# Attention's output kept as f16 halves and turned by DMA, and a deeper second layernorm, in a graph attention and mixture of experts layer

**Profiler page.** How to read it: one execution, slowest core, us unless ns; L and a number is a source line. 1 busy time by engine, 2 the same in 40 slices (tenths; PEclk the granted TensorE clock), 3 DMA queues, 4 the chain that set the end, 5 groups by cost and what they waited for, 6 DMA issues and landing times. The chain is left out here.

```text
span 2377.6 us, 63082 instructions
## 1 busy us (share of the span) xinstructions
PE 2109.2 (89%) x23837; PEld 1718.9 (72%) x23838; DVE 1920.0 (81%) x4444; ACT 1769.1 (74%) x2572; POOL 725.4 (31%) x614
## 2 busy tenths in 40 slices
PE   3959999999999999999999999999999956517993
PEld 2636888888888888888888888888878844416882
DVE  4638999999999999999999999999999938573444
ACT  2447989898998989898998989898998843403441
POOL 3002223232322223232222323222232339105771
PEclk9978999999999999999999999999999979558997
DMA  5772233323333333332333233332332145405666
GB/s 138 177 211 64 77 97 82 99 80 86 97 84 91 83 90 85 96 91 75 99 82 98 79 87 97 84 91 79 95 83 53 29 165 182 121 0 112 152 147 212
DMA packets 190092, 240.82 MB, mean 101 GB/s; under 512 B 78752, under 2 KB 146080, under 8 KB 189600
## 3 DMA queue, kind: packets, MB, share of 16 engines
q1 hardware_dynamic: 177488, 207.87, 32.8%
q0 software_dynamic: 8832, 26.22, 3.7%
q10 hardware_dynamic: 3536, 3.41, 0.4%
HBM read 141.09 MB, written 29.49 MB: 72 GB/s over the span
## 5 line engine op out<-in xcount | busy, mean ns | idle before, releaser
L648 ACT ACTIVATE prob<-scores 128x768 f32<-128x768 f32 (+1 forms) x832 | 726.4, 873 | 41.3 <-PE scores L721 26.1
L719 PE MATMUL scores<-Q,K 128*128 128x256 f16 x2704 | 737.9, 273 | 0.2 <-ACT prob_hl L650 0.2
L720 PE MATMUL scores<-Q,K 128*128 128x256 f16 x2704 | 737.6, 273 | 0.0
L650 ACT ACTIVATE prob_hl<-scores 128x768 f16<-128x768 f32 (+1 forms) x832 | 730.0, 877 | 0.0
L562 DVE TENSOR_TENSOR prob_hl<-prob,prob_hl 128x768 f16<-128x768 f32 (+1 forms) x624 | 651.9, 1045 | 59.9 <-ACT prob_hl L650 59.9
L735 PE MATMUL outp<-V,prob_hl 128*128 128x129 f16 x5408 | 586.8, 222 | 3.8 <-DVE prob_hl L562 2.1
L737 PE MATMUL outp<-V,prob_hl 128*128 128x65 f16 x5408 | 563.9, 194 | 0.0
L549 DVE CUSTOM_DVE_ANT_0 ring<-ring,mask 128x512 f32<-128x512 f32 (+1 forms) x784 | 499.0, 672 | 64.2 <-PE ring L698 58.0
L735 PEld LDWEIGHTS outp<-V,prob_hl 128*128 128x128 f16 x5408 | 487.9, 97 | 39.2 <-POOL prob_hl L516 9.5
L698 PE MATMUL ring<-K,Q 128*128 128x512 f16 (+1 forms) x1456 | 476.9, 370 | 39.2 <-ACTq L665 24.5
L737 PEld LDWEIGHTS outp<-V,prob_hl 128*128 128x128 f16 x5408 | 483.2, 98 | 7.1
(11 more groups left out here) (181 smaller groups left out, 1960.0 us busy)
## 6 DMA issues: line engine op xcount, KB each, us to landing
K<-K SPq DMA_DIRECT2D x104, 416.0 KB, 4.0
stage<-in_adj SPq DMA_DIRECT2D x97, 416.0 KB, 3.3
stage<-in_adj_t SPq DMA_DIRECT2D x97, 416.0 KB, 4.3
stage<-in_we POOLq DMA_DIRECT2D x16, 512.0 KB, 5.1
q_dram<-qk SPq DMA_DIRECT2D x52, 128.0 KB, 2.4
K<-qk SPq DMA_DIRECT2D x52, 128.0 KB, 2.5
Q<-q_dram SPq DMA_DIRECT2D x104, 64.0 KB, 3.3
att_dram<-att SPq DMA_DIRECT2D x52, 128.0 KB, 2.2
```

Source lines behind the costliest of these rows:

```text
L648: a.activation(prob[:, g % 2, 0:cols], scores[:, g % 2, 0:cols], ACT.Exp)
L650: a.activation(prob_hl[:, g % 2, HI, 0:cols], scores[:, g % 2, 0:cols], ACT.Exp).then_inc(probs_done, 1)
L719: pe.matmul(o, K[:, h, t * P:(t + 1) * P], Q[:, parity, h, :], start=True, stop=False)
L720: pe.matmul(o, K2[:, u, t * P:(t + 1) * P], Q2[:, u, :], start=False, stop=False)
```

**Timings so far.**

| what | value |
|---|---|
| time, median of three (lowest, highest) | 2380.64 us (2380.31, 2381.4) |
| the profiled execution: its time, its span | 2379.3 us, 2377.6 us |
| busy share: TensorE, VectorE, ScalarE, GpSimd | 89%, 81%, 74%, 31% |
| attention's last VectorE instruction | ends at 1923 us |
| split of the expert weights on GpSimd | 1951 to 2032 us |
| projection of attention's output: first LO half on VectorE | 1934 us |
| last logit taken out of the gate | 2082 us |
| transposing DMA of a 256 KB chunk in the gate: issue to landing | 3.1 us median |

**Task.**

```python
x = x + gnn(layernorm(x), adj, Wks, Wqs, Wvs, Wo)      # masked softmax attention over all nodes
x = x + ffn(layernorm(x), ...)                         # top-2 of 8 experts

# gnn
atts = einsum('hqk,hmk->hqm', queries, keys) / 8 - 1e16 * (1 - adj)
return einsum('hqm,hmk,hko->qo', softmax(atts), values, Wo)
# ffn
gate = softmax(relu(x @ gw1 + gb1) @ gw2 + gb2)        # top 2, softmax of the two
out += combine[:, e:e+1] * (gelu(x @ we1[e] + be1[e]) @ we2[e] + be2[e])   # for each expert e
```

**Patch.** In `attend` GpSimd writes attention's output as two f16 halves, which takes two operations more per step, and SyncE stores them with two DMAs. In `mix` the split, the transposes and their copies are gone: transposing DMAs bring `att_dram` straight into the layout of the projection, six chunks ahead. The small loads move to ScalarE's queue, x comes in three pieces, and GpSimd starts on the expert weights when 16 of 26 tiles are projected. The second layernorm has four buffers of halves instead of two and is prepared four chunks ahead; its loops and those of `project` are written out.

```diff
@@ attend, GpSimd, end of a step
-                    g.wait_ge(stored, (s - u) * 8 + 16)
-                    g.tensor_tensor(o[:, :, 0:DK], o[:, :, 0:DK], o[:, :, DK + 1:VW], ALU.add).then_inc(att_sum, 1)
-                    g.wait_ge(att_sum, s + 1)
+                    g.tensor_tensor(o[:, :, 0:DK], o[:, :, 0:DK], o[:, :, DK + 1:VW], ALU.add).then_inc(out_chain, 1)
+                    g.wait_ge(out_chain, s * 3 + 1)
                     g.wait_ge(inv_done, s + 1)
-                    g.tensor_tensor(att[:, :, u * DK:(u + 1) * DK], o[:, :, 0:DK],
-                                    inv[:, u, :].unsqueeze(2).to_broadcast([P, 2, DK]), ALU.mult).then_inc(att_done, 1)
+                    g.wait_ge(stored, (s - u) * 16 + 32)
+                    over_dims = inv[:, u, :].unsqueeze(2).to_broadcast([P, 2, DK])
+                    g.tensor_tensor(att[:, HI, :, u * DK:(u + 1) * DK], o[:, :, 0:DK], over_dims, ALU.mult).then_inc(out_chain, 1)
+                    g.tensor_tensor(o[:, :, DK + 1:VW], o[:, :, 0:DK], over_dims, ALU.mult).then_inc(out_chain, 1)
+                    g.wait_ge(out_chain, s * 3 + 3)
+                    g.tensor_tensor(att[:, LO, :, u * DK:(u + 1) * DK], o[:, :, DK + 1:VW],
+                                    att[:, HI, :, u * DK:(u + 1) * DK], ALU.subtract).then_inc(att_done, 1)
@@ mix, SyncE
-            with sp.Fori(1, CHUNKS) as c:
-                for u in range(2):
-                    sp.wait_ge(att_lo, c * 2 + u - 1)
-                    sp.dma_start(att[:, u, :], att_dram[c, :, u, :]).then_inc(att_in[u], 16)
+            for c in range(CHUNKS):
+                if c >= TURNED:
+                    sp.wait_ge(proj_done, 2 * (c - TURNED) + 2)
+                sp.dma_start_transpose(attT_in[:, c % TURNED], att_dram[c].rearrange("t p a d -> (t p) (a d)")).then_inc(att_in[c % TURNED], 16)
@@ mix, GpSimd
-            g.wait_ge(x_in, 16)
+            g.wait_ge(proj_done, 16)
             for u in range(2):
                 g.dma_start(stage1[:, u], we1[u]).then_inc(stage_in[u], 16)
@@ mix, VectorE
-            for t in range(2):
-                att_low(t, t)
-            with v.Fori(0, CHUNKS - 1) as c:
-                for u in range(2):
-                    att_low(c * 2 + u + 2, u)
-                    add_projection(c * 2 + u, u)
+            for (first, end), loaded in zip(X_LOADS, x_in):
+                v.wait_ge(loaded, 16)
+                for t in range(2 * first, 2 * end):
+                    v.wait_ge(proj_done, t + 1)
+                    v.tensor_tensor(x1[:, t, :], proj[:, t % 2, 0:D], x1[:, t, :], ALU.add).then_inc(x1_done, 1)
+                    v.wait_ge(x1_done, t + 1)
+                    v.bn_stats(stats[:, t, :], x1[:, t, :]).then_inc(norm["stats"], 1)
...
-            over_ahead(v, (lambda c, i: normal.centre(v, c, i), lambda c, i: normal.low(v, c, i)), relu_low)
+            over_ahead(v, (lambda c, i: normal.centre(v, c, i), lambda c, i: normal.low(v, c, i)), relu_low, ROWS)
@@ mix, ScalarE: no att_high, no copy_att_turned
-            att_high(0, 0)
-            over_tiles(a, project_tile)
-            copy_att_turned(TILES - 1, 1)
+            a.dma_start(tables[:, :], table_values).then_inc(tables_in, 16)
...
@@ mix, TensorE: no transposes
-                pe.wait_ge(att_t, t + 1)
+            for t in range(TILES):
+                c, u = divmod(t, 2)
+                pe.wait_ge(att_in[c % TURNED], 16 * (c // TURNED + 1))
+                if t >= 2:
+                    pe.wait_ge(x1_done, t - 1)
                 for n, (ap, wp, k) in enumerate((ap, wp, k) for k in range(AT) for ap, wp in TERMS):
```

More of the change, by code:

```diff
@@ L60 @@
 LOADS = ((0, 5), (5, 10), (10, CHUNKS))
+X_LOADS = ((0, 3), (3, 8), (8, CHUNKS))
+TURNED = 6
+ROWS = 4
 GROUPS = [4, 3, 3, 3, 3, 3, 3, 4]
@@ L81, in by_twos @@
 def by_twos(eng, body):
-    with eng.Fori(0, CHUNKS // 2) as two:
+    for two in range(CHUNKS // 2):
         for i in range(2):
@@ L88, with __init__ @@
 class Normalise:
-    def __init__(self, sems, turned_in, src, stats, xT, half, small, rows_stored=None):
+    def __init__(self, sems, turned_in, src, stats, xT, half, small, landings=16):
         self.s, self.turned_in, self.src, self.stats, self.xT = sems, turned_in, src, stats, xT
@@ L96, in __init__ @@
         self.moments, self.std, self.rstd, self.work = small
-        self.rows_stored = rows_stored
+        self.landings, self.buffers = landings, len(turned_in)
     def moments_of(self, v, loaded):
@@ L102, in moments_of @@
             v.wait_ge(sem, 16)
-            with v.Fori(first, end) as c:
+            for c in range(first, end):
                 for u in range(2):
@@ L147, in high @@
     def high(self, a, c, i):
+        r = c % self.buffers
         a.wait_ge(self.s["xn"], c * 2 + 2)
[L149 to L152, removed]
+        a.wait_ge(self.turned_in[r], self.landings * (c // self.buffers + 1))
+        a.activation(self.xh[:, r], self.xn[:, i], ACT.Copy).then_inc(self.s["xh"], 1)
@@ L154, in low @@
     def low(self, v, c, i):
+        r = c % self.buffers
         v.wait_ge(self.s["xh"], c + 1)
-        v.tensor_tensor(self.xl[:, i], self.xn[:, i], self.xh[:, i], ALU.subtract).then_inc(self.s["xl"], 1)
+        v.tensor_tensor(self.xl[:, r], self.xn[:, i], self.xh[:, r], ALU.subtract).then_inc(self.s["xl"], 1)
     def turn(self, sp, c, i):
+        r = c % self.buffers
         sp.wait_ge(self.s["xl"], c + 3)
         sp.dma_start_transpose(self.xT[:, bass.ds(c * 2, 2)].rearrange("p t a k n -> p (t a k) n"),
-                               self.rows[:, i].rearrange("p u a d -> p (u a d)")).then_inc(self.turned_in[i], 16)
+                               self.rows[:, r].rearrange("p u a d -> p (u a d)")).then_inc(self.turned_in[r], 16)
@@ L163, in begin, with wait_all @@
     def begin(self, sp):
-        for i in range(2):
-            sp.sem_inc(self.turned_in[i], 16)
+        for turned in self.turned_in:
+            sp.sem_inc(turned, self.landings)
     def wait_turned(self, pe, c, i):
-        pe.wait_ge(self.turned_in[i], (c - i) * 8 + 32)
+        pe.wait_ge(self.turned_in[c % self.buffers], self.landings * (c // self.buffers + 2))
+    def wait_all(self, engine):
+        for r, turned in enumerate(self.turned_in):
+            engine.wait_ge(turned, self.landings * (1 + len(range(r, CHUNKS, self.buffers))))
@@ L171, with over_ahead @@
 TURNS = (CHUNKS - 3) // 2
 assert TURNS + 3 == H and all(2 * (2 * two + 4) * H >= TILES * (two + 1) for two in range(TURNS))
-def over_ahead(eng, prepare, use):
-    def whole(c, i):
+def over_ahead(eng, prepare, use, ahead=2):
+    for c in range(ahead):
         for part in prepare:
[L179 to L188, removed]
+            part(c, c % 2)
+    for c in range(CHUNKS):
+        n = c + ahead
+        use(c, c % 2, [lambda part=part: part(n, n % 2) for part in prepare] if n < CHUNKS else [])
@@ L265, in _ @@
                 normal.turn(sp, c, c)
-            with sp.Fori(0, TURNS) as two:
+            for two in range(TURNS):
                 for i in range(2):
@@ L388, in attend @@
         out_sb = sb("out_sb", [P, 2, 2, VW], F32)
-        att = sb("att", [P, 2, 2 * DK], F32)
+        att = sb("att", [P, 2, 2, 2 * DK], F16)
         inv = sb("inv", [P, 2, 2], F32)
@@ L411, in attend @@
         lo_done, pool_lo_done = sem("lo_done"), sem("pool_lo_done")
-        out_copied, inv_done, att_done, att_sum, stored = (sem("out_copied"), sem("inv_done"), sem("att_done"),
-                                                           sem("att_sum"), sem("stored"))
+        out_copied, inv_done, att_done, out_chain, stored = (sem("out_copied"), sem("inv_done"), sem("att_done"),
+                                                           sem("out_chain"), sem("stored"))
         block = ctx.enter_context(nc.Block())
@@ L500, in pair_of_steps @@
                 sp.wait_ge(att_done, step + 4)
-                sp.dma_start(att_dram[c, :, :, bass.ds(pair * 2 * DK, 2 * DK)], att[:, :, :]).then_inc(stored, 16)
-            sp.sem_inc(stored, 16)
+                for part in (HI, LO):
+                    sp.dma_start(att_dram[c, :, :, part, bass.ds(pair * 2 * DK, 2 * DK)].rearrange("t p d -> p t d"),
+                                 att[:, part, :, :]).then_inc(stored, 16)
+            sp.sem_inc(stored, 32)
             over_pairs(sp, pair_of_steps)
-            sp.wait_ge(stored, 16 + 16 * CHUNKS * PAIRS)
+            sp.wait_ge(stored, 32 + 32 * CHUNKS * PAIRS)
             sp.wait_ge(stage_in, 32 * ((CHUNKS - 1) * H + 1))
@@ L828, in mix @@
         hid_hl = sb("hid_hl", [P, 2, 2, MT * C], F16)
-        att = hid[:, 0, :].rearrange("p (u n) -> p u n", u=2)
-        att_hl = hid_hl[:, 0, :, :].rearrange("p a n -> p (a n)").rearrange("p (u a n) -> p u a n", u=2, a=2)
         attT = sb("attT", [P, 2, 2 * AT * P], F16)
-        assert MT * C == 2 * AT * P
         relu = sb("relu", [P, 2, P], F32)
@@ L842, in mix @@
```

(97 more changed lines are left out.)

**Outcome.** Slower: a run takes 3.6% more time than it did.

The changed kernel takes 2468.81 us (2464.47 to 2472.18) against 2381.02 us: a ratio of 1.0365, 95% interval 1.0352 to 1.0378. It is slower by 88 us.

What follows compares the result with a forecast made beforehand. The prediction took attention, chained through GpSimd, to hold most of the span. It summed 2380.6 + 57 (attention) - 22 (last part) = 2416 us; likeliest 2414, range 2365 to 2450 us, slower at 0.74.

Steps and rivals of the forecast that it cites:

- this chain: In attention, GpSimd copies out, adds and scales sums before making group 1's low half; TensorE takes it 0.05 us later, no slack.
- my estimate is 0.75 us per step: In attention, two added GpSimd operations of about 0.40 us each, and a wait between them, delay group 1's low half.
- I put the loss at 0.55 us a step: In attention, the net loss per step after what TensorE gives back; 104 steps give 57 us slower.
- 57 were forecast: Attention's total loss in us: 0.55 us a step over 104 steps.
- The give-back: In attention, TensorE regains little later, since its VectorE waits, 0.9 us a step, lie mostly ahead of group 1.
- 22 us forecast as gained: Net gain of the last part: projection 42 us sooner, less 20 us given back in layernorm and gate.
- 42 forecast: The projection, without split, transposes and copies, ends near 1987 us, 42 us sooner.
- the 2 us a tile: Estimated time of each projection tile once the split, transposes and copies are gone.
- The giving back: VectorE operations slowed beside GpSimd's expert-weight split leave the projection but return in layernorm and gate, costing 20 us.
- its term of 20 us: Size allowed for the layernorm and gate falling into GpSimd's time on the expert weights.

**Why the prediction was right in its direction and wrong in its size.**

The main cause. The kernel is 88 us slower because each of attention's 104 steps became 0.87 us longer: GpSimd's two added operations, and a wait moved with them, stand in front of the low half of group 1, for which TensorE waits. The prediction named this chain, with no slack between GpSimd's half and TensorE's use of it, and that held. Put alone into the kernel before, the two operations and the moved wait made it 91.5 us slower (2471.4 us); moved behind the low half of group 1 in the changed kernel, with all their work kept and GpSimd's loop written out, they cost 70 us less (2398.4 us). TensorE's weight loads wait 118.5 us for that half in the changed kernel, against 8.3 us before.

The step that failed is the size of this delay: "my estimate is 0.75 us per step" and "I put the loss at 0.55 us a step". The chain grew by 1.04 us a step and a step by 0.87 us, so attention lost 89 us where 57 were forecast. Two terms were too small or missing. The two added operations take 0.84 us from start to start and not 0.75: the second scaling starts 0.36 us after the HI half, with no wait between them, but the LO half, which waits for the scaling, 0.48 us after it. And the way from the add to the next operation, which was not in the estimate, grew by 0.19 us: the add itself takes 0.04 us longer, and the gap behind it, into which the wait for the earlier stores was moved, is 0.23 us instead of 0.08. The wait by itself does not explain that gap: with GpSimd's loop written out and the same waits in it, it was 0.08 us. What in the looped form costs it, no run separates.

The give-back was sized nearly right in us, 0.2 forecast and 0.17 measured, but in the two runs it goes with the delay: with one operation more in the kernel before 0.32 us in the chain cost 0.28 us a step, with two 1.04 us cost 0.87, about 85% in both.

A second effect was not forecast. GpSimd's late low half of group 1 also runs into VectorE's low half of group 2: in 85 of 97 steps of the changed kernel that one took over 1.2 us, 1.37 in the mean and up to 1.7, where the kernel before shows 0.96. VectorE's mean over all its low halves went from 1045 to 1109 ns. Whether this lengthened the steps is not shown: TensorE's waits for VectorE fell all the same, from 93.5 to 66.2 us. The Trainium skill, page "SBUF — State Buffer", section "Who interferes with whom", says that a VectorE instruction with two inputs in SBUF contends with a GpSimd instruction that reads SBUF. The traces agree: these halves read both inputs from SBUF, and so does the 128-column low half of the gate, which took 4.01 us beside GpSimd's split of the expert weights and 0.29 us alone, while the addition with one input in PSUM took 0.42 us beside it.

The last part: 22 us forecast as gained, nothing measured. The projection did get shorter, by 37 us for 42 forecast; the 2 us a tile, for which no row was given, came out (26 tiles in 52 us), and TensorE waited 15.3 us of that for the transposing loads. The giving back was seen, "these operations leave the projection and come back in the layernorm and the gate", but its term of 20 us, for which no row was given either, was too small: the layernorm and gate took 36.9 us longer. With the split of the expert weights held back until the last logit, in one execution, the stretch from the first centring to the last logit took 45.5 us instead of 82.6, and VectorE's operations in it 23.9 us instead of 60.9: the whole loss there is VectorE's operations made longer beside GpSimd. Each chunk of the gate has five VectorE operations of the kinds that were held up (two centrings, three low halves); two tiles of the projection had two.

The head of the kernel, whose loops are written out, became 4.2 us shorter, which the prediction left out. With the sizes measured the sum closes: -4.2 + 88.9 - 37.2 + 36.9 + 0.3 = 84.7 us, the difference of the spans of the two profiled executions.

**What to carry to other kernels.**

An engine that is busy 31% of the time can still hold the chain that sets the pace: look at when its result is ready and when the next engine takes it, and put new work on it behind that result, not ahead. Count a dependent operation with its wait, from start to start, not by its busy time, and count the waits that move with it. And when a stage is shortened, look at what ran beside it: the engine it shared time with now runs beside the next stage, and if that one is more sensitive the gain is gone (here 37 us gained and 37 lost). Pushing that engine's work further back may only move the loss: with GpSimd's split of the weights held back to the last logit the kernel took 2464.5 us, as long as the changed kernel's fastest execution.

**What the runs showed of the hardware that was not expected.**

VectorE's centring, a tensor-scalar operation with one tensor input in SBUF, was also held up by GpSimd: two of them took 4.09 us beside the split and 0.73 us without it. The length of the hold does not follow the VectorE operation's size: one low half of 128 columns took 4.01 us, about as long as the two GpSimd operations of 1.9 us each that ran beside it, and others of the same size beside the split took 0.69 or 2.20 us.
